# First attention: where TensorE's first pair of maximum matmuls stands among the scores of a step

**Trace summary.** The page is one execution under the profiler, slowest core; times in us unless marked ns, Lnnn a source line. Parts: engine busy times, 40 slices in busy tenths (PEclk is TensorE's granted clock), DMA queues, the critical chain, the costliest instruction groups (busy, mean ns, idle before and its releaser), DMA issues. The chain is left out here.

```text
span 2704.2 us, 40511 instructions
## 1 busy us (share of the span) xinstructions
PE 2331.7 (86%) x13536; PEld 1037.3 (38%) x13536; DVE 2123.0 (79%) x3879; ACT 1469.3 (54%) x2018; POOL 891.3 (33%) x905
## 2 busy tenths in 40 slices
PE   7638999999999999999999969789955877679889
PEld 4302222222222222222222227667732544456556
DVE  7768999999999999999999925633534666678886
ACT  3305777777777777777777745434423545332222
POOL 5711231132321313313123225530543434333333
PEclk9958999999999999999999979879987888799999
DMA  7793042231321412314101044233620000000000
GB/s 182 155 132 56 21 72 40 56 58 31 61 51 45 66 33 52 60 34 78 33 17 33 19 166 162 100 117 97 189 78 17 9 8 8 34 8 12 14 12 18
DMA packets 132665, 164.61 MB, mean 61 GB/s; under 512 B 23824, under 2 KB 110224, under 8 KB 131696
## 3 DMA queue, kind: packets, MB, share of 16 engines
q1 hardware_dynamic: 123888, 137.63, 21.2%
q0 software_dynamic: 8192, 23.34, 3.8%
q10 hardware_dynamic: 384, 1.05, 0.3%
HBM read 106.57 MB, written 52.49 MB: 59 GB/s over the span
## 5 line engine op out<-in xcount | busy, mean ns | idle before, releaser
L614 DVE TENSOR_REDUCE b_max<-b_ps_m 128x1 f32<-128x512 f32 x2048 | 1318.5, 685 | 64.1 <-PE b_ps_m L660 53.4
L590 ACT ACTIVATE b_p<-b_ps_s 128x1024 f32<-128x1024 f32 x1024 | 992.5, 1021 | 359.6 <-PE b_ps_s L681 359.4
L694 PE MATMUL b_ps_o<-b_p,v_all 128*17 128x512 f32 x4096 | 539.4, 598 | 7.6 <-POOL b_p L557 7.6
L681 PE MATMUL b_ps_s<-b_q,b_k 99*128 99x512 bf16 (+3 forms) x2432 | 536.4, 349 | 0.8 <-ACT b_p L590 0.2
L660 PE MATMUL b_ps_m<-b_mk,b_mq 64*128 64x512 bf16 x2048 | 410.2, 396 | 101.2 <-DVE b_max L614 67.6
L557 POOL TENSOR_TENSOR b_p<-b_p,b_e 128x512 f32<-128x512 f32 (+1 forms) x304 | 320.0, 1069 | 515.2 <-ACT b_p L590 503.1
L660 PEld LDWEIGHTS b_ps_m<-b_mk,b_mq 64*128 64x128 bf16 x2048 | 101.6, 93 | 724.6 <-DVE b_max L614 658.6
L681 PEld LDWEIGHTS b_ps_s<-b_q,b_k 99*128 99x128 bf16 x2432 | 187.4, 98 | 247.9 <-ACT b_p L590 113.5
L533 POOL TENSOR_TENSOR b_shift<-b_far,b_max 128x16 f32<-128x16 f32 x64 | 12.4, 215 | 544.5 <-DVE b_max L608 544.5
L694 PEld LDWEIGHTS b_ps_o<-b_p,v_all 128*17 128x17 f32 x4096 | 67.9, 95 | 129.0 <-issue 102.7
L959 POOL DMA_INDIRECT c_gt<-expert_outs,c_out_pos x64 | 61.6, 962 | 158.7 <-DMA expert_outs<-c_ye 139.8
(11 more groups left out here) (276 smaller groups left out, 2887.3 us busy)
## 6 DMA issues: line engine op xcount, KB each, us to landing
b_q<-qk_parts SPq DMA_DIRECT2D x384, 64.0 KB
qk_parts<-a_parts SPq DMA_DIRECT2D x32, 384.0 KB, 3.3
b_k<-qk_parts SPq DMA_DIRECT2D x48, 256.0 KB, 9.1
c_xg<-expert_rows SPq DMA_DIRECT2D x78, 128.0 KB, 2.1
expert_outs<-c_ye SPq DMA_DIRECT2D x78, 128.0 KB, 1.7
b_mk<-qk_parts SPq DMA_DIRECT2D x64, 128.0 KB, 5.5
attention_out<-b_o SPq DMA_DIRECT2D x32, 256.0 KB, 2.6
c_o<-attention_out SPq DMA_DIRECT2D x8, 1024.0 KB, 5.7
```

The lines of the kernel that those rows point to most:

```text
L590: act.activation(pp[:, n % RING], ps_s[:, pi], ACT.Exp).then_inc(s_exp, 1)
L614: dve.tensor_reduce(mx4[:, u % 2, row, kc:kc + 1], ps_m[:, slot_of(n) % MAXBUF], AX.X, ALU.max).then_inc(s_red, 1)
L681: last = pe.matmul(ps_s[:, pi, h, lo:hi], kk[:, g % 2, 2 * pi + h, kt * P:(kt + 1) * P], qq[:, u % 2, side, 2 * pi + h, lo:hi], start=True ...
L694: last = pe.matmul(ps_o[VW * j:VW * j + VR, :], k.v_all[:, g // NG * KT + kt, g % NG * HG + j], pp[:, (2 * t + j // 2) % RING, j % 2], sta ...
```

**Old kernel.**

- time, median of 3 runs: 2704.78 us (2703.53 to 2707.9)
- the profiled execution's own time: 2706.01 us
- its span: 2704.2 us
- TensorE matmul, busy in the whole span: 2331.7 us (86%)
- VectorE, busy: 2123.0 us (79%)
- ScalarE, busy: 1469.3 us (54%)
- TensorE matmul busy, 600 to 800 us: 195.08 of 200 us
- VectorE busy, 600 to 800 us: 192.53 of 200 us
- ScalarE busy, 600 to 800 us: 147.98 of 200 us
- granted TensorE clock, 600 to 800 us: 1.00

**Reference program.**

```python
def _L0_attn_ref(hidden_states, Wq, bq, Wk, bk, Wv, bv, Wo, bo, rel_bias):
    q = shape(hidden_states @ Wq + bq)
    k = shape(hidden_states @ Wk + bk)
    v = shape(hidden_states @ Wv + bv)
    scores = jnp.einsum('bhqd,bhkd->bhqk', q * scale, k)
    ...
    scores = scores + position_bias * 8.0
    attn = jax.nn.softmax(scores.astype(jnp.float32), axis=-1).astype(scores.dtype)
    ctx_out = jnp.einsum('bhqk,bhkd->bhqd', attn, v)
    ctx_out = ctx_out.transpose(0, 2, 1, 3).reshape(B, S, N_EMBD)
    return ctx_out @ Wo + bo
...
x = L0_attn_hidden_states
x = x + _L0_attn_ref(_layernorm(x, axis=-1), ...)
x = x + _L0_ffn_ref(_layernorm(x, axis=-1), ...)
x = x + _L1_attn_ref(_layernorm(x, axis=-1), ...)
x = x + _L1_ffn_ref(_layernorm(x, axis=-1), ...)
```

**Change tried.** TensorE issues the second half of a step's scores after the first pair of maximum matmuls, not before it. The turn, when there is one, moves with the pair. Nothing else changes, on any engine.

```diff
--- before.py
+++ after.py
@@ -708,9 +708,9 @@
                     if qc == 0:
                         pe.wait_ge(s_kv[g % 2], START + (g // 2 + 1) * 16 * LOADS_KV)
                 scores(t, 0)
-                scores(t, 1)
                 turn(t + AHEAD)
                 max_pair(t + AHEAD, 0)
+                scores(t, 1)
                 if t >= LAG:
                     products(t - LAG)
                 max_pair(t + AHEAD, 2)
```

**Predicted.** VectorE's reductions bound the even step of 2.61 us; uneven pairs give 1.79 + 1.30 = 3.09 us, taken as 3.07. That is 0.46 more in 490 steps, 225 us: 2930 us, range 2880 to 2965.

**After the run.** The kernel now needs 9.3% more time.

The kernel became slower: 2961.65 us, the median of 4 runs (2957.56 to 2965.81), against 2706.34 us before (4 runs). The ratio is 1.0933, with a 95% interval of 1.0891 to 1.0974. That is 255 us more.

The account below looks back on a forecast made before the run.

Parts of the forecast that it names:

- The direction and the mechanism: Pairs of maximum matmuls in a step: uneven spacing makes VectorE run dry about 0.48 us; slower, chance 0.94.
- The size: Whole kernel: 2930 us predicted, range 2880 to 2965, from 225 us more over 490 steps.
- The term that was too small: Each step in which pairs are issued: 3.07 us instead of 2.61, that is 0.46 more.
- overlap: Segments of a changed step may overlap a little, so 3.07 us is taken instead of 3.09 at most.
- a step of 2.61 us is bound by VectorE: Step before the change: VectorE's four reductions of 0.65 us each set its length, while pairs come evenly.
- The chain of 19 reductions without a gap: VectorE before the change: 19 reductions take 12.40 us without a gap, 0.65 each, four a step.
- The loop: From one pair through its first reduction to the next pair, with three banks: 0.41, 0.65 and about 0.26, 1.3 us.
- no slack: Pair to next pair before the change: the 1.3 us through a reduction leaves nothing spare in the 1.31 us interval.
- The last term: From the end of a reduction, near 1476.29, to the start of the next pair at 1476.55: about 0.26 us.
- The way to a faster kernel: TensorE runs far enough ahead, second pair not late, drain at 32 turning steps shrinks: about 2665 us; faster, chance 0.03.
- The turn, once in 16 steps: At the step that turns the shifts, the wait moves but costs about the same.
- The clock: TensorE's clock stays granted in full at some 84% busy; if it falls, the time goes up.

**Why the prediction was right, and where it missed.**

**The main cause.** The change made the kernel 255 us slower (2706.34 to 2961.65 us, ratio 1.0933, interval 1.0891 to 1.0974) because the two pairs of maximum matmuls in a step are no longer evenly spaced. Before, they came every 1.30 us, with equal work of TensorE between them. After, the second follows 1.85 us behind the first, as TensorE has half of the scores and all the products to do between them. The first then follows the second by 1.26 us, since three banks let TensorE begin a pair only after the first reduction of the pair before. The step went from 2.60 to 3.11 us, and 490 steps x 0.51 = 250 us.

**The direction and the mechanism** were predicted, and the runs bear them out. The rival was that the split of the scores itself costs, or TensorE's extra change from one kind of matmul to another. With both pairs side by side, the scores whole, no added work and one such change fewer, the intervals became 2.28 and 1.26 us and the kernel took 3143.24 us. With the scores of a step split but the work between the pairs equal again, the step was back at 2.59 us and the kernel at 2762.23 us, its remaining 56 us over the kernel before lying mostly in waits that come once in 16 steps. With the change in place and the reduction reading only half of each tile, the long interval stayed at 1.85 us, the short one fell from 1.26 to 0.99, and the kernel took 2800.96 us.

**The size** was predicted as 2930 us, with a range of 2880 to 2965: the measured time lies in it, near its upper end. The term that was too small is the step, 0.46 us more forecast and 0.51 measured. The prediction had taken half of the scores as half of the 0.98 us that whole scores take, 0.49 us; the trace after shows 0.53 (from 1477.18 to 1477.71). If a half costs its own streaming and a part that is paid once for each group, 0.97 for a whole (1014.51 to 1015.48, in the kernel before with the shorter reduction) and 0.53 for a half give 0.44 for the streaming and some 0.09 us for that part. Only one half lies in the long interval, and in the short one TensorE waits for a bank anyway. So the extra change of kind adds 0.53 - 0.49 = 0.04 us a step, about 490 x 0.04 = 20 of the 255 us. The Trainium skill's "TensorEngine Tiling (Array Packing)", section "Key Properties", says that changing the tiling mode drains TensorE. Here maximum pairs use 64 rows, scores 99 and products 17 columns at a time. The 0.09 us fits that, but no run here separates such a drain from other costs of starting a group. The pair and the products took 0.01 us more each (0.33 and 0.99). So the long interval, 1.79 us in the sum, measured 1.85. The prediction also took 0.02 us off for overlap, which was not there. Against this it had 1.30 us for the loop, which measured 1.26.

**One step of the reasoning failed**, though it cost the sum nothing: that "a step of 2.61 us is bound by VectorE". With the reduction cut to half of each tile in the kernel before, VectorE's busy time fell from 192.53 to 115.34 of 200 us and the step stayed at 2.60. TensorE bound it, its 0.32 + 0.98 us twice a step without a gap. The chain of 19 reductions without a gap had looked like a full engine, 0.65 us each. But one reduction alone takes 0.69 us and two that are both ready take 1.29, so the second costs 0.60 to 0.61, its end overlapping the next one's start. Four cost some 2.43 us, and VectorE had about 0.17 us a step to spare. A row of merged instructions does not show such small waits.

**The loop was right partly by luck.** The prediction put together 0.41 us to the first reduction, 0.65 for it and 0.26 until the next pair, and concluded "no slack". The last term was read where TensorE was busy with the products until the next pair, so it is not the time of a release, and a loop read in this way equals the interval whatever the true loop is. Where TensorE waited for the bank, in the changed kernel, the terms were 0.42, 0.69 and 0.15 us: 1.26, against intervals of 1.30, so there was 0.04 us of slack. The errors, 0.04 too little and 0.11 too much, partly cancelled. The forecast held because its sum used only TensorE's work and this loop, and both were near their true size.

**The smaller terms held.** The way to a faster kernel, that TensorE would run ahead and the second pair would not be late, did not come: the median step in the trace after is 3.11 us, so the long interval stands in nearly all of them. The turn, once in 16 steps, costs about the same: a chunk beyond its 16 steps took 43.03 - 16 x 2.60 = 1.4 us before and 51.22 - 16 x 3.11 = 1.5 after. The clock stayed granted in full (1.00 from 600 to 800 us), with TensorE busy 173.64 of 200 us.

**That ScalarE idled more was a consequence**, not a cause: its idle time ahead of the exponentials rose from 359.6 to 556.6 us because the steps got longer. With both pairs side by side and the scores whole it rose to 764.9 us. And TensorE's idle time ahead of the scores was 0.8 us in the whole program, before the change as after it.

**What to carry to other kernels.**

Where one engine feeds another through a ring of only three buffers, and both are near their limit, what counts is not only how much the feeder does in a step but how evenly its feeds are spaced: the longest gap adds to the time, and the ring's own loop (produce, consume, release) keeps the shorter ones from paying it back. So add up the feeder's work between each two feeds, take for each interval the larger of that and the loop, and sum. Here this gave the step within 0.04 us in four cases forecast beforehand: 3.07 for 3.11 in the changed kernel, 2.85 for 2.84 with the shorter reduction in it, 2.60 for 2.59 with the work between the pairs equal, and 3.54 for 3.54 with the pairs side by side. The two forecasts that failed cut a group whose halves each took as long as the whole (below). Read the loop where the feeder waits for it, not where the feeder is busy. Whether a fourth bank would have helped was not tested. The Trainium skill's "Perfetto Trace Analysis", section "Optimization Strategy", names the same sign, a gap that repeats on an engine that should be full, as a possible want of PSUM; the repeated 0.34 us of TensorE here is such a gap, in front of a ring of three banks; no run here gave it more.

**What the runs showed of the hardware that was not expected.**

The products of two heads, issued alone, took TensorE as long as those of four: 0.98 us from the start of the group to the next group's (1003.62 to 1004.60), against 0.98 for all four heads. Each head has its own 32 partitions of the output, and the four heads' matmuls run side by side: in the changed kernel's trace the four of them start within 0.02 us (1477.71 to 1477.73). Halving the group in each step cost the kernel over 400 us (3192.72 and 3150.28 us against 2706). The "Key Properties" section of the Trainium skill's page "TensorEngine Tiling (Array Packing)" says that different tiles can multiply in parallel; the runs agree.

A reduction of 512 columns out of PSUM took 0.69 us alone, but two that were both ready took 1.29 us together. The first two lines are from the kernel with its products in halves and its scores whole, the last from the changed kernel with the shorter reduction:

```profile
1004.41 1.29 DVE L614 TENSOR_REDUCE b_max<-b_ps_m 128x1 f32<-128x512 f32 x2 [0.97 <-PE b_ps_m L660]
...
1007.97 0.69 DVE L614 TENSOR_REDUCE b_max<-b_ps_m 128x1 f32<-128x512 f32 x1 [0.94 <-PE b_ps_m L660]
...
1001.68 0.76 DVE L614 TENSOR_REDUCE b_max<-b_ps_m 128x1 f32<-128x256 f32 x2 [0.23 <-PE b_ps_m L660]
```

In the trace the second of a pair starts 0.61 us behind the first with 512 columns, and 0.34 us with 256 (0.42 alone, 0.76 for two). So about 2 x 0.34 - 0.61 = 0.07 us of it does not shrink with the width. Someone who takes the duration of one instruction, 0.69 us, for its share of a full engine puts it 0.08 us too high.
